# Expert stage of a routed feed-forward kernel: unrolled steps, one early load of the token rows, and a copy of the high first-layer weights to a fixed place

### Which function is being tuned?

```python
def _L0_ffn_ref(x, wr, br, w1, b1, w2, b2):
    scores = jnp.einsum('bsh,he->bse', x, wr) + br
    expert_id = jnp.argmax(scores, axis=-1)
    h = jnp.einsum('bsh,ehf->ebsf', x, w1) + b1[:, None, None, :]
    h = jax.nn.gelu(h, approximate=False)
    y = jnp.einsum('ebsf,efh->ebsh', h, w2) + b2[:, None, None, :]
    one_hot = jax.nn.one_hot(expert_id, E, dtype=x.dtype)
    return jnp.einsum('ebsh,bse->bsh', y, one_hot)
...
x = x + jnp.tanh(g_ffn[0]) * _L0_ffn_ref(_layernorm(x, axis=-1), ...)
```

### What does the change do?

The expert stage's steps are all unrolled. The experts of eight tiles are packed in one number, read once into a register on each engine. The rows of a tile are loaded once, into a ring of eight (before, twice: for the layer norm and for the residual), and the first four loads are issued before weight pieces 7 and 8. For every tile but the first, SyncE copies the high part of its expert's w1 (128 x 2048 float16, 512 KB) within SBUF to one of two fixed places `w1c`, from which PE reads; the low part is still addressed through the register. The transposes move from the start of a step into its chunks, and from tile s-1 to tile s. The bias and the residual are added early, and the last tile's low part is made by DVE in two halves instead of by POOL. The output ring has four places instead of two.

```diff
+    RING = 8
+    OUTS = 4
+    SEMS = 4
...
+        DIGITS = 8
+        QP = -(-NT // DIGITS)
+        assert NE ** DIGITS <= 2 ** 24
+        epad = sb("epad", [P, QP, DIGITS], F32)
+        epow = sb("epow", [P, QP, DIGITS], F32)
         qtab = sb("qtab", [P, QP], I32)
+        qsum = sb("qsum", [P, QP], F32)
...
-        ra = sbi("ra", [P, 2, RW], F32)
-        rb = sbi("rb", [P, 2, RW], F32)
+        rr = sbi("rr", [P, RING, RW], F32)
         xnf = sbi("xnf", [P, 2, D], F32)
         fxh = sbi("fxh", [P, 2, DK, P], F16)
         fxl = sbi("fxl", [P, 2, DK, P], F16)
         hid = sbi("hid", [P, 2, FC, P], F32)
         hh = sbi("hh", [P, 2, FC, P], F16)
         hl = sbi("hl", [P, 2, FC, P], F16)
-        yb = sbi("yb", [P, D], F32)
-        yt = sbi("yt", [P, D], F32)
-        yo = sbi("yo", [P, 2, D], F32)
+        yo = sbi("yo", [P, OUTS, D], F32)
+        w1c = sbi("w1c", [P, 2, WE], F16)
...
-        def fsteps(eng, body):
-            for s in range(FPEEL):
-                body(s, s % GROUP)
-            with eng.Fori(FPEEL // GROUP, NT // GROUP) as q:
-                for r in range(GROUP):
-                    body(GROUP * q + r, r)
-            for s in range(NT - NT % GROUP, NT + FLAG):
-                body(s, s % GROUP)
+        def fsteps(body):
+            for s in range(NT + FLAG):
+                body(s, s % 2)
 
         PAD_SPLIT = (3, 5)
         FIRST = 4
 
         def fhas(s, lag):
-            return not isinstance(s, int) or 0 <= s - lag < NT
+            return 0 <= s - lag < NT
+
+        def experts(eng):
+            regs = [eng.value_load(qtab[0:1, q:q + 1], min_val=0, max_val=NE ** DIGITS - 1) for q in range(QP)]
+            return lambda t: regs[t // DIGITS] // NE ** (t % DIGITS) % NE
...
-            def load_rows(t, buf, sems):
-                r = sp.value_load(rtab[0:1, bass.ds(t, 1)], min_val=0, max_val=NE * CAP)
-                if isinstance(t, int) and t == 0:
-                    sp.wait_ge(padded, 16 * (PAD_SPLIT[1] + 1))
-                    sp.wait_ge(pool_padded, 16 * (NE - PAD_SPLIT[1]))
-                    for i in range(ROWS):
-                        sp.wait_ge(row_free[i], 16 * (T // ROWS))
-                sp.dma_start(buf, rowbuf[bass.ds(r, P), :]).then_inc(sems, 16)
-            for t in range(FIRST):
-                wait(sp, f_xn, t - 1)
-                load_rows(t, ra[:, t % 2, :], ld_ra[t % 2])
-                if t in (1, 2):
-                    load_piece(EARLY + t - 1)
-
-            def fbody(s, quad):
-                par = quad % 2
-                if not isinstance(s, int) or FIRST <= s + 1 < NT:
-                    wait(sp, f_xn, s)
-                    load_rows(s + 1, ra[:, 1 - par, :], ld_ra[1 - par])
-                if fhas(s, 4):
-                    t = s - 4
-                    wait(sp, f_yo, t - 1)
-                    wait(sp, f_id, t - 1)
-                    load_rows(t, rb[:, par, :], ld_rb[par])
-                if isinstance(s, int) and s - 1 in AT_FSTEP and AT_FSTEP[s - 1] + 2 < NP:
+            for i in range(ROWS):
+                sp.wait_ge(row_free[i], 16 * (T // ROWS))
+            sp.wait_ge(padded, 16 * (PAD_SPLIT[1] + 1))
+            sp.wait_ge(pool_padded, 16 * (NE - PAD_SPLIT[1]))
+
+            def load_rows(t):
+                r = sp.value_load(rtab[0:1, t:t + 1], min_val=0, max_val=NE * CAP)
+                sp.dma_start(rr[:, t % RING, :], rowbuf[bass.ds(r, P), :]).then_inc(ld_r[t % SEMS], 16)
+            for t in range(SEMS):
+                load_rows(t)
+            sp.wait_ge(tabs_ok, 1)
+            expert = experts(sp)
+
+            def copy_high(t):
+                e = expert(t)
+                if t < FPEEL:
+                    sp.wait_ge(w_lo, 2 * e + 1)
+                if t >= 2:
+                    sp.wait_ge(f_h, 2 * (t - 1))
+                sp.dma_start(w1c[:, t % 2, :], wflat[:, 0:(NE - 1) * EXP + WE][:, bass.ds(e * EXP, WE)])\
+                    .then_inc(w_cp[t % 2], 16)
+            copy_high(1)
+            for p in (EARLY, EARLY + 1):
+                load_piece(p)
+
+            def fbody(s, par):
+                if s - 1 in AT_FSTEP and AT_FSTEP[s - 1] + 2 < NP:
                     load_piece(AT_FSTEP[s - 1] + 2)
-            fsteps(sp, fbody)
+                if s + SEMS < NT:
+                    sp.wait_ge(f_xn, s + 1)
+                    wait(sp, f_yo, s + SEMS - RING + 1)
+                    load_rows(s + SEMS)
+                if 2 <= s < NT:
+                    copy_high(s)
+            fsteps(fbody)
...
-            def fbody(s, quad):
-                par = quad % 2
-                if fhas(s, 2):
+            def fbody(s, par):
+                if 0 <= s - 2 < NT - 1:
                     t = s - 2
                     pool.wait_ge(f_hh, t + 1)
                     wait(pool, f_y, t - 1)
                     pool.tensor_tensor(hl[:, par, :, :], hid[:, par, :, :], hh[:, par, :, :],
                                        ALU.subtract).then_inc(f_hl, 1)
                 if fhas(s, 5):
-                    pool.wait_ge(f_id, s - 5 + 1)
-                    pool.wait_ge(f_yo, s - 5 + 1)
+                    t = s - 5
+                    pool.wait_ge(f_id, t + 1)
+                    pool.wait_ge(f_yo, t + 1)
                     pool.sem_inc(passed, 1)
-                    pool.indirect_dma_start(outf[:, :], bass.IndirectOffsetOnAxis(ids[:, 1 - par, :], 0),
-                                            yo[:, 1 - par, :], None, bounds_check=NTOK - 1,
-                                            oob_is_err=False).then_inc(f_sc[1 - par], 16)
-            fsteps(pool, fbody)
-            for i in range(2):
-                pool.wait_ge(f_sc[i], 16 * ((NT + 1 - i) // 2))
+                    pool.indirect_dma_start(outf[:, :], bass.IndirectOffsetOnAxis(ids[:, t, :], 0),
+                                            yo[:, t % OUTS, :], None, bounds_check=NTOK - 1,
+                                            oob_is_err=False).then_inc(f_sc[t % OUTS], 16)
+            fsteps(fbody)
+            for i in range(OUTS):
...
+            expert = experts(act)
+
+            def fbody(s, par):
                 if fhas(s, 1):
                     t = s - 1
                     act.wait_ge(f_xt, t + 1)
@@ -700,7 +713,7 @@
                                    ACT.Copy).then_inc(f_xh, 1)
                 if fhas(s, 2):
                     t = s - 2
-                    e = act.value_load(etab[0:1, bass.ds(t, 1)], min_val=0, max_val=NE - 1)
+                    e = expert(t)
...
+            expert = experts(pe)
 
             def part_of(e, at, n):
                 return wflat[:, at:at + (NE - 1) * EXP + n][:, bass.ds(e * EXP, n)]
 
-            def fbody(s, quad):
-                par = quad % 2
-
-                if quad == 0:
-                    group = s // GROUP
-                    packed[0] = pe.value_load(qtab[0:1, bass.ds(group, 1)], min_val=0,
-                                              max_val=NE ** DIGITS - 1)
-
-                def e_of(digit):
-                    return packed[0] // NE ** digit % NE
-                if fhas(s, 1):
-                    t = s - 1
+            def turned(t, k):
+                if k == 0:
                     pe.wait_ge(f_xn, t + 1)
                     wait(pe, f_xl, t - 1)
+                ins = pe.transpose(ps[t % 2][:, k * P:(k + 1) * P], xnf[:, t % 2, k * P:(k + 1) * P], ident[:, :])
+                if k == DK - 1:
+                    ins.then_inc(f_xt, 1)
+
+            def fbody(s, par):
+                if fhas(s, 0) and not fhas(s, 2):
                     for k in range(DK):
-                        ins = pe.transpose(ps[1 - par][:, k * P:(k + 1) * P], xnf[:, 1 - par, k * P:(k + 1) * P],
-                                           ident[:, :])
-                    ins.then_inc(f_xt, 1)
-
-
+                        turned(s, k)
                 if fhas(s, 4):
-                    t = s - 4
-                    e_out = e_of(quad)
-                    if isinstance(s, int) and s < FPEEL:
+                    e_out = expert(s - 4)
+                    if s < FPEEL:
                         pe.wait_ge(w_lo, 2 * e_out + 2)
-                    pe.wait_ge(f_hl, t + 1)
-                    wait(pe, f_yo, t - 1)
+                    wait(pe, f_yo, s - 4 - 1)
                 if fhas(s, 2):
-                    t = s - 2
-                    e_in = e_of(2 + quad)
-                    if isinstance(s, int) and s < FPEEL:
-                        pe.wait_ge(w_lo, 2 * e_in + 1)
-                    pe.wait_ge(f_xl, t + 1)
-                    wait(pe, f_ge, 2 * (t - 1))
+                    e_in = expert(s - 2)
+                    if s == 2:
+                        pe.wait_ge(w_lo, 1)
+                    else:
+                        pe.wait_ge(w_cp[s % 2], 16 * ((s - 2 + 1) // 2))
+                    pe.wait_ge(f_xl, s - 2 + 1)
                 for c in range(FC):
+                    half, low = c // (FC // 2), c % (FC // 2)
```

(175 more changed lines are left out.)

### Where does the old version spend its time?

The page is one execution under the profiler, slowest core; times in us unless marked ns, Lnnn a source line. Parts: engine busy times, 40 slices in busy tenths (PEclk is TensorE's granted clock), DMA queues, the critical chain, the costliest instruction groups (busy, mean ns, idle before and its releaser), DMA issues.

```text
span 371.2 us, 9904 instructions
## 1 busy us (share of the span) xinstructions
PE 317.5 (86%) x2824; PEld 249.3 (67%) x2825; DVE 269.7 (73%) x723; ACT 218.1 (59%) x847; POOL 154.4 (42%) x136
## 2 busy tenths in 40 slices
PE   4999997988889998998783079999999989999980
PEld 4897765666667876776672066776767767768750
DVE  2799656789898888888866938999975564656642
ACT  1358569995958886877732347776744444344320
POOL 8061022334434443553522404264645463646552
PEclk9999999999999999999997569999999999999997
DMA  6940420340404110000117485767622222221110
GB/s 204 363 144 1 141 87 2 128 129 29 143 29 144 41 34 29 28 28 28 43 45 252 151 280 172 246 212 260 201 72 58 65 57 63 59 66 36 47 38 1
DMA packets 27821, 38.56 MB, mean 104 GB/s; under 512 B 3145, under 2 KB 23717, under 8 KB 27653
## 3 DMA queue, kind: packets, MB, share of 16 engines
q1 hardware_dynamic: 22245, 30.94, 25.7%
q0 software_dynamic: 2016, 4.63, 3.6%
q10 hardware_dynamic: 3520, 2.49, 2.3%
HBM read 32.62 MB, written 6.34 MB: 105 GB/s over the span
## 4 chain that ended last, share of the span: by engine, by line
PE 61%; ACT 13%; DVE 12%; issue 5%; DMA 4%; POOL 2%; SPq 0%; ACTq 0%; DVEq 0%; POOLq 0%
PE ps L907 18%; PE ps L919 15%; ACT WALL L645 8%; PE ps L843 8%; PE ps L809 6%; PE ps L822 3%; DVE ptl L1108 2%; PE ps L762 2%; PE ps L779 2%; PE ps L742 2%; DMA stage<-in_L_ffn_w_dram 2%; ACT WALL L395 2%; DMA WALL<-in_L_xattn_Wk_dram 1%; PE ps L882 1%; POOL WALL L564 1%
## 5 line engine op out<-in xcount | busy, mean ns | idle before, releaser
L907 PE MATMUL ps<-fxh,WALL 128*128 128x128 f16 x736 | 95.0, 223 | 2.9 <-issue 1.5
L645 ACT ACTIVATE WALL<-ps,nb 128x77 f32<-128x77 f32 x256 | 79.1, 368 | 27.7 <-DVE nb L1035 23.5
L709 ACT ACTIVATE hid<-ps,b1c 128x128 f32<-128x128 f32 x184 | 52.6, 371 | 58.0 <-PE ps L907 57.5
L907 PEld LDWEIGHTS ps<-fxh,WALL 128*128 x736 | 66.1, 99 | 26.8 <-issue 6.8
L582 POOL TENSOR_TENSOR hl<-hid,hh 128x1024 f16<-128x1024 f32 x23 | 50.3, 2187 | 77.1 <-DVE hh L1193 77.1
L907 PE MATMUL ps<-fxl,WALL 128*128 128x128 f16 x368 | 73.8, 222 | 0.0
L919 PE MATMUL ps<-WALL,hh 128*128 x184 | 69.4, 381 | 1.8 <-DVE yo L1179 1.8
L564 POOL TENSOR_TENSOR WALL<-WALL,rz 128x1232 f32<-128x1232 f32 x16 | 36.1, 2255 | 66.5 <-DVE rz L1094 66.5
L645 ACT ACTIVATION_READ_ACCUMULATOR WALL<-ps,nb 128x1 f32 x256 | 62.7, 250 | 0.0
L919 PE MATMUL ps<-WALL,hl 128*128 x184 | 49.8, 273 | 0.0
L809 PE MATMUL ps<-WALL,xth 128*128 128x462 f16 (+1 forms) x192 | 48.5, 336 | 0.4 <-ACT WALL L645 0.4
(11 more groups left out here) (145 smaller groups left out, 586.7 us busy)
## 6 DMA issues: line engine op xcount, KB each, us to landing
stage<-in_L_ffn_w_dram SPq DMA_DIRECT2D x16, 1024.0 KB, 5.4
ra<-rowbuf SPq DMA_DIRECT2D x23, 130.0 KB
rb<-rowbuf SPq DMA_DIRECT2D x23, 130.0 KB, 2.2
WALL<-in_x_dram SPq DMA_DIRECT2D x4, 512.0 KB, 10.8
xr<-in_x_dram ACTq DMA_DIRECT2D x16, 128.0 KB, 2.1
WALL<-in_L_xattn_Wq_dram SPq DMA_DIRECT2D x1, 1024.0 KB, 9.7
WALL<-in_L_xattn_Wv_dram SPq DMA_DIRECT2D x1, 1024.0 KB, 10.9
WALL<-in_L_xattn_Wo_dram SPq DMA_DIRECT2D x1, 1024.0 KB, 12.2
```

Of the source, the lines that this page charges most:

```text
L645: ins = act.activation(probs[:, par, h * KEYS:(h + 1) * KEYS], S[g][:, (h - h0) * KEYS:(h - h0 + 1) * KEYS], ACT.Exp, bias=nb[:, h:h + 1], ...
L709: ins = act.activation(hid[:, par, cc, :], ps[2 + 2 * par + g][:, c * P:(c + 1) * P], ACT.Gelu, bias=b1c[:, bass.ds(e * FC + cc, 1)], scal ...
L907: ins = pe.matmul(dst, part_of(e_in, q * WE + k * F + c * P, P), r[:, par, k, :], start=(k == 0 and i == 0), stop=(k == DK - 1 and i == 2))
```

### How long did it take before?

| what | value |
|---|---|
| time, median of 3 (lowest to highest) | 373.25 us (372.7 to 374.23) |
| span of the profiled execution | 371.2 us |
| PE busy | 317.5 us (86%) |
| DVE, ACT, POOL busy | 269.7, 218.1, 154.4 us |
| expert stage's matmuls, first layer (L907) | 48 for each of 23 tiles |
| expert stage's matmuls, second layer (L919) | 16 for each of 23 tiles |
| POOL `hl<-hid,hh` (L582), mean | 2187 ns |
| DVE cast `hh<-hid` (L1193), mean | 691 ns |
| DVE `yo<-yt,gates,rb` (L1179), mean | 1201 ns |
| weight piece from issue to landing, median | 5.4 us |

### What was expected?

It took PE to bound the kernel where the change acts; -9.5 (steps) - 2.5 (tail) + 6 (start) + 2.7 (copy waits) = -3.3 us, from 373.25 to 370 us, 8 times in 10 between 361 and 377 us.

### What happened to the run time?

Change in run time: +6.5%.

The change made the kernel slower: 396.81 us (median of 4, 394.83 to 398.22) against 372.98 us before (median of 4 beside it, 371.85 to 374.23), a ratio of 1.0646 with a 95% interval of 1.06 to 1.0692. The profiled execution went from a span of 371.2 to one of 394.8 us, 23.6 us more.

What follows compares the result with a forecast made beforehand.

Steps and rivals of the forecast that it cites:

- 2.7 us for all waits on copies: SyncE issues each copy behind a piece that waits for a split: 2.7 us lost, at tile 2 above all.
- saturated DMA engines at 378 us: Pieces and copies saturate DMA through seven steps, PE waits about 1.2 us more in each; slower by over 0.5%: chance 0.32.
- reading the high weights from a fixed place brings nothing within the chunks: Inside the chunks PE already streams its columns without gaps, so fixed addresses for the high weights gain nothing there.
- The late start: Rows, table reads and a copy ahead of piece 7 delay its issue; PE's first layer of tile 1 slips about 6 us.
- The gain of 0.45 us a step: Between chunks and step, unrolling, hoisted loads and early transposes save 0.45 us in each of some 21 steps, 9.5 us.
- The tail: Last tile's low part from DVE in halves instead of 2.19 us of POOL, and a shorter closing addition: 2.5 us gained.

Runs made afterwards that it cites:

- early pieces, no copies: Changed kernel with weight pieces 7 and 8 issued between the first four row loads and without the copies into w1c: 372.86 us, ratio 1.0031.
- all five variants: Changed kernel without copies 1.0102; with ring of 10 1.0455; with pieces 7 and 8 issued early 1.0487; the latter without copies 1.0031; that with xnf first 0.982.
- no copies, xnf first: Changed kernel without copies, pieces 7 and 8 issued early, DVE computing xnf ahead of the two output additions: 366.86 us, ratio 0.982.

### Why was the prediction wrong?

It forecast 370 us (361 to 377); the kernel took 396.81 us.

**The main cause is the copy of the high weights to the fixed place.** With the copies taken out and PE addressing all weights through the register, the kernel took 375.6 us, 1.0102 of the time before instead of 1.0646: 20 of the 23.6 us. The prediction had 2.7 us for all waits on copies. That is the step that failed. Measured by the start of a tile's fourth gelu, the copies cost 2.7 us at tile 1, 7.3 us at tile 2 and 20.6 us at tile 19: most of it in the steady steps, where the prediction had next to nothing.

- It costed the copy as traffic, and as an issue that may be late at tile 2. It did not follow SyncE's order through a steady step. Two fixed places mean that a copy may start when a step ends and must have landed one step (5.8 us) later. SyncE issues the copy behind the row load of a later tile; in a ring of eight places that waits for an output addition, which DVE makes behind a cast that waits for the gelus. In the step ahead of tile 11 the copy left 4.5 us after its place was free and landed 5.1 us after its issue, 9.6 us in all. It was so in every step of tiles 4 to 18: the copies left 4.2 to 4.6 us late, and PE stood idle for 1.1 to 2.2 us ahead of 10 of these 15 tiles, each time until 0.1 to 0.3 us after a copy's landing. Even a copy that lands in 3.0 us is too late: from tile 12 to tile 14 the first layer's 5.7 us, 4.3 us to the issue, 3.0 us to the landing and 0.1 us to PE's start make 13.0 us for two steps, which take 11.7 us without a gap. A ring of ten, the same bytes, took 7 us off (ratio 1.0455), and the steps from tile 9 on ran without a gap, at 5.86 us.
- The slower case that it did name, saturated DMA engines at 378 us, has the right direction and only a part in it. They were 0.96 to 0.98 busy from 235 to 245 us, while tile 2 lost 4.5 us; from 260 to 350 us they were at 0.44, and with the larger ring at 0.47 in a faster kernel.
- That reading the high weights from a fixed place brings nothing within the chunks held: they are 0.66 us apart before and after. At a step's transposes and first chunk it gave about 0.1 us (with a ring of ten steps took 5.86 us, without copies 5.96), far less than the copy's waits.

**The late start was right in kind and too small in size**: about 6 us forecast, 9.5 us measured at tile 1 (2.7 of them gone without the copies, of which one stands ahead of piece 7). Piece 7 went out 6.9 us after the first row instead of 1.6 (5.3 us, close to what was forecast), landed 0.9 us later after its issue, and the first row itself went out 3.3 us later. Of these 3.3 us, 1.0 is an attention stage that ended later in this execution, 1.6 a last padding scatter that landed later, and 0.6 the register read that now follows the waits. Weight pieces 7 and 8 put back between the row loads made the ratio 1.0487 with the copies (6 us) and 1.0031 without (2.6 us).

**The gain of 0.45 us a step did not come, though it was there.** Without the copies steps took 5.96 us from tile 3 to 19, against 6.13 before. The prediction did not see that the transposes, now inside the chunks, wait for xnf, and that the change puts xnf behind two output additions. There it also runs beside GpSimd's `hl` and takes 1.54 instead of 0.41 us. With xnf computed first (early pieces, no copies) steps were 5.62 us and the kernel took 366.86 us, 0.982 of the time before. So unrolling, the single row load and early transposes were worth about as much as forecast: 0.5 us a step.

**The tail** was forecast at 2.5 us. From tile 19 to the end of the span the changed kernel was 2.4 us shorter; 0.8 us of this are the steps up to tile 22, in which the copies were no longer late, so that the tail itself is 1.6 us.

### What carries over to other kernels?

A copy that PE must wait for is costed by its turnaround, from the moment its place is free to its landing, against the one step that a pair of places gives; follow the issuing queue in its order, for any wait ahead of the copy delays it. Before adding a copy, look whether the reader is slowed by the addressing at all. When work is moved earlier on one engine, check that what feeds it moves earlier too, and beside which engine that feeder will now run.

### What did the runs show of the hardware?

- DVE's 128x256 float32 `tensor_scalar` took 0.41 us, but 1.53 us when it began within GpSimd's 2.12 us subtraction; begun at 299.76 us, it ended at 301.29 us, 0.15 us after GpSimd's end at 301.14. The Trainium skill, page "SBUF — State Buffer", section "Who interferes with whom", says that `tensor_scalar` can enter a mode of VectorE that uses two ports, that in this mode it contends with GpSimd for a shared pair, and that whoever issues first has it for the whole instruction. The trace agrees, though it does not show the mode: started 0.17 us before GpSimd, the same operation took 0.41 us, and GpSimd's subtraction 2.22 us.
- The 512 KB copy within SBUF took 2.9 to 5.3 us from issue to landing, 3.1 in the median of 22. By the Trainium skill, page "DMA: Bandwidth & Descriptors", section "Anatomy of one DMA — SWDGE (gpsimd) path", a DMA costs 2.0 us and its bytes at 436 GB/s, an estimate of 3.2 us for this one; that fit is for GpSimd's queue, this is SyncE's, and the median of 3.1 us agrees. It doesn't give the 5.3 us.
- PE's granted clock was 0.50 from 230 to 235 us and from 240 to 245 us (1.2 instead of 2.4 GHz), after PE had stood idle for 7.7 and 4.3 us. Six first-layer matmuls then took 0.64 instead of 0.34 us. From 230 to 250 us the mean granted clock was 0.68, and 0.94 without the copies: these waits cost more than their length.
- Just after a wait, the stretch between the two transposes took 0.93 us with weights addressed through the register and 0.82 us with the fixed place, as the timelines of the kernel without copies and of the ring of ten show:

```profile
299.71 0.33 PE L881 MATMUL ps<-ident,xnf 128*128 128x128 f32 x1
300.64 0.27 PE L881 MATMUL ps<-ident,xnf 128*128 128x128 f32 x1
```

```profile
302.30 0.33 PE L884 MATMUL ps<-ident,xnf 128*128 128x128 f32 x1
303.12 0.27 PE L884 MATMUL ps<-ident,xnf 128*128 128x128 f32 x1
```

A step's first chunk took 0.73 us with the register (no copies, xnf first) and 0.66 us with the fixed place (ring of ten). Elsewhere in the step fixed addresses showed no gain.

- GpSimd's last padding scatter showed 2.76 us in place of 0.96 in the changed kernel and 2.66 to 2.76 in all five variants. Which part of the change does this was not tried.
